# Two narrow attentions in a four-layer network: weighing one tile later, head transposes three, projections four; the residual moved to ScalarE and GpSimd

**Profiler page.** How to read it: one execution, slowest core, us unless ns; L and a number is a source line. 1 busy time by engine, 2 the same in 40 slices (tenths; PEclk the granted TensorE clock), 3 DMA queues, 4 the chain that set the end, 5 groups by cost and what they waited for, 6 DMA issues and landing times. The chain is left out here.

```text
span 1916.2 us, 47327 instructions
## 1 busy us (share of the span) xinstructions
PE 1554.9 (81%) x19231; PEld 1189.2 (62%) x19231; DVE 1200.8 (63%) x2575; ACT 778.5 (41%) x1278; POOL 399.6 (21%) x433
## 2 busy tenths in 40 slices
PE   5899999888357668889668996999689999994195
PEld 4677777643226358567535774888667777773195
DVE  3566666634776963679876886777646666665054
ACT  3444444331463734145411554222244444442063
POOL 0121221200013220222124220000212122222653
PEclk9999999989559769789879998999899999997598
DMA  9000000000000000010001000000020000004124
GB/s 207 2 2 2 3 2 2 3 22 0 13 1 1 1 7 1 1 38 3 2 3 41 2 2 1 1 0 0 12 78 3 2 3 2 3 2 67 54 66 126
DMA packets 58296, 37.38 MB, mean 20 GB/s; under 512 B 15762, under 2 KB 54900, under 8 KB 58100
## 3 DMA queue, kind: packets, MB, share of 16 engines
q1 hardware_dynamic: 55796, 29.82, 6.8%
q0 software_dynamic: 2304, 4.74, 0.7%
HBM read 25.08 MB, written 9.47 MB: 18 GB/s over the span
## 5 line engine op out<-in xcount | busy, mean ns | idle before, releaser
L293 PE MATMUL bank<-ctxT,even 96*128 96x256 f32 x512 | 126.2, 393 | 24.4 <-PEq L48 24.4
L811 PE MATMUL bank<-l2f_xnT,odd 128*128 (+1 forms) x512 | 132.9, 383 | 0.6 <-DVEq L2639 0.6
L310 PE MATMUL bank<-even,ctxT 96*64 96x512 f32 x512 | 124.0, 605 | 0.6 <-ACT l0x_q L421 0.3
L544 POOL TENSOR_TENSOR l0x_prob<-l0x_prob,l0x_share 128x1024 f32<-128x1024 f32 x32 | 60.9, 1904 | 296.7 <-DVE l0x_share L494 296.7
L293 PEld LDWEIGHTS bank<-ctxT,even 96*128 96x128 f32 x512 | 96.1, 198 | 37.7 <-issue 24.8
L544 POOL TENSOR_TENSOR l3x_prob<-l3x_prob,l3x_share 128x1024 f32<-128x1024 f32 x32 | 60.8, 1900 | 272.2 <-DVE l3x_share L494 272.2
L838 ACT ACTIVATE l2f_silu<-bank 128x256 f32<-128x256 f32 x128 | 49.0, 383 | 128.7 <-PE bank L811 128.7
L811 PEld LDWEIGHTS bank<-l2f_xnT,odd 128*128 128x128 f32 x512 | 88.3, 193 | 7.6 <-DVEq L2639 0.8
L826 PEld LDWEIGHTS bank<-odd,l2f_hidden 128*128 128x128 f32 x512 | 76.0, 193 | 19.3 <-DVE l2f_hidden L857 12.0
L826 PE MATMUL bank<-odd,l2f_hidden 128*128 128x128 f32 x512 | 80.3, 280 | 7.8 <-DVE l2f_hidden L857 7.7
L490 DVE TENSOR_REDUCE l0x_total<-l0x_prob 128x16 f32<-128x1024 f32 x32 | 39.0, 1220 | 67.3 <-ACT l0x_prob L430 67.3
(11 more groups left out here) (428 smaller groups left out, 3948.7 us busy)
## 6 DMA issues: line engine op xcount, KB each, us to landing
odd<-in_L_ffn_w SPq DMA_DIRECT2D x2, 1408.0 KB, 8.9
expert_rows<-l3f_blank SPq DMA_DIRECT2D x1, 2580.0 KB, 16.3
l3f_rows<-expert_rows SPq DMA_DIRECT2D x40, 64.5 KB, 1.9
odd<-in_L_ffn_W SPq DMA_DIRECT2D x10, 256.0 KB, 5.5
x<-in_x SPq DMA_DIRECT2D x4, 512.0 KB, 8.4
odd<-in_L_ffn_W SPq DMA_DIRECT2D x1, 2048.0 KB, 9.4
l3f_blank<-expert_results SPq DMA_DIRECT2D x4, 512.0 KB, 6.0
out_x<-x SPq DMA_DIRECT2D x4, 512.0 KB, 3.5
```

The source lines that it names most:

```text
L293: last = pe.matmul(ring[bank][:, e * GT:(e + 1) * GT], wk[:, p * P:(p + 1) * P], k.ctxT[0:C, g * GT:(g + 1) * GT], start=True, stop=True)
L310: last = pe.matmul(ring[b][r * SEQ:(r + 1) * SEQ, :], k.ctxT[0:C, at:at + SEQ], w[:, :, r, :], start=True, stop=True)
L544: pool.tensor_tensor(a.prob[u % 3][:, :, :], a.prob[u % 3][:, :, :], spread(a.share[u % 2][:, :], SEQ), ALU.mult).then_inc(a.prob_ready, 1)
L811: last = pe.matmul(out, self.up[:, e, c * P:(c + 1) * P], moving, start=True, stop=True)
```

**Old kernel.**

| | before |
|---|---|
| median of 3 runs | 1916.81 us (1915.59 to 1921.40) |
| the profiled execution's own time | 1917.91 us |
| its span in the profile | 1916.2 us |
| TensorE (PE) busy | 1554.9 us, 81% |
| VectorE (DVE) busy | 1200.8 us, 63% |
| ScalarE (ACT) busy | 778.5 us, 41% |
| GpSimd (POOL) busy | 399.6 us, 21% |
| weighing matmuls of l2xa, first to last start | 828.8 to 944.0 us |
| weighing matmuls of mlaa, first to last start | 1042.8 to 1167.6 us |

**Reference program.**

```python
def _L2_xattn_ref(x, y, wq, bq, wk, bk, wv, bv, wo, bo):
    q, k, v = heads(x @ wq + bq), heads(y @ wk + bk), heads(y @ wv + bv)   # 16 heads of 8
    scores = jnp.einsum('bqhd,bkhd->bhqk', q, k) / jnp.sqrt(8.0)
    attn = jax.nn.softmax(scores, axis=-1)
    out = jnp.einsum('bhqk,bkhd->bqhd', attn, v).reshape(B, SQ, D_EMBED)
    return out @ wo + bo

def mla(xn, ...):                       # the same, with rotary positions
    scores = jnp.einsum('bqhd,bkhd->bhqk', qq, kk) * scale
    scores = jnp.where(causal[None, None], scores, jnp.finfo(scores.dtype).min)
    probs = jax.nn.softmax(scores, axis=-1)
    y = jnp.einsum('bhqk,bkhd->bqhd', probs, v).reshape(B, S, H)
    return y @ W_o

x = x + _L2_xattn_ref(_layernorm(x), ctx_768, ...)
x = x + _L2_ffn_ref(_layernorm(x), ...)         # x + mla(...), then x + moe(...)
```

**Modification.** narrow_attention gets another order of the work; no arithmetic is added except a copy of the projected tile. TensorE weighs tile t-1 after the transposes of tile t, transposes the heads of t-3 and projects t-4; the head transpose now stands ahead of the scores and the projection ahead of the transposes. probT gets a second buffer. The projection is copied from PSUM to SBUF by ScalarE, GpSimd adds it to the residual, and VectorE keeps the statistics, five tiles behind. VectorE divides and takes statistics ahead of the softmax instead of after it. GpSimd makes the keys four turns ahead in its own order.

```diff
@@ -2136,21 +2136,23 @@
 
         keys = [sb(f"keys{i}", [D, GROUP_HEADS, P]) for i in range(2)]
         prob = [sb(f"prob{i}", [P, H, SEQ]) for i in range(2)]
-        probT = sb("probT", [P, H // 2, P])
+        probT = [sb(f"probT{i}", [P, H // 2, P]) for i in range(2)]
         top = [sb(f"top{i}", [P, H]) for i in range(2)]
         share = [sb(f"share{i}", [P, H]) for i in range(2)]
         heads = [sb(f"heads{i}", [P, D]) for i in range(2)]
         headsT = sb("headsT", [D, P])
+        projection = [sb(f"projection{i}", [P, D]) for i in range(2)]
 
 
         S, T, O, W = k.banks[:, 0:4, 0:GROUP_HEADS * SEQ], k.ps[2], k.r6, k.r7
-        turned_heads, projection = W[:, 0:P], W[:, P:P + D]
+        turned_heads, projected_heads = W[:, 0:P], W[:, P:P + D]
         keys_ready = sem("keys_ready")
         scored, top_ready, shifted = sem("scored"), sem("top_ready"), sem("shifted")
         exp_ready, turned, probT_ready = sem("exp_ready"), sem("turned"), sem("probT_ready")
         weighed, share_ready, heads_ready = sem("weighed"), sem("share_ready"), sem("heads_ready")
         heads_turned, headsT_ready = sem("heads_turned"), sem("headsT_ready")
-        projected, updated, stats_done = sem("projected"), sem("updated"), sem("stats_done")
+        projected, projection_ready = sem("projected"), sem("projection_ready")
+        updated, stats_done = sem("updated"), sem("stats_done")
         block = ctx.enter_context(nc.Block())
         AHEAD = 2
 
@@ -2190,32 +2192,32 @@
                 for p in range(H // 2):
                     for b in range(2):
                         rows = slice(b * SEQ, (b + 1) * SEQ)
-                        last = pe.matmul(O[rows, p * PAIR:(p + 1) * PAIR], probT[:, p, rows],
+                        last = pe.matmul(O[rows, p * PAIR:(p + 1) * PAIR], probT[t % 2][:, p, rows],
                                          nw.v[:, 2 * t + b, p * PAIR:(p + 1) * PAIR], start=True, stop=True)
                 last.then_inc(weighed, 1)
 
             def turn_heads(t):
                 pe.wait_ge(heads_ready, t + 1)
-                after(pe, updated, t)
+                after(pe, projection_ready, t)
                 pe.transpose(turned_heads, heads[t % 2][:, :], k.ident[:, :]).then_inc(heads_turned, 1)
 
             def project(t):
                 pe.wait_ge(headsT_ready, t + 1)
-                pe.matmul(projection, headsT[:, :], wo, start=True, stop=True).then_inc(projected, 1)
+                pe.matmul(projected_heads, headsT[:, :], wo, start=True, stop=True).then_inc(projected, 1)
 
             for u in range(AHEAD):
                 scores(u)
-            for t in range(TILES):
-                turn(t)
+            for t in range(TILES + 4):
+                if t >= 4:
+                    project(t - 4)
+                if t < TILES:
+                    turn(t)
+                if 3 <= t < TILES + 3:
+                    turn_heads(t - 3)
                 if t + AHEAD < TILES:
                     scores(t + AHEAD)
-                if t >= 1:
-                    turn_heads(t - 1)
-                weigh(t)
-                if t >= 1:
-                    project(t - 1)
-            turn_heads(TILES - 1)
-            project(TILES - 1)
+                if 1 <= t <= TILES:
+                    weigh(t - 1)
 
         @block.scalar
         def _(act):
@@ -2228,17 +2230,24 @@
                 act.wait_ge(heads_turned, t + 1)
                 act.copy(headsT[:, :], turned_heads).then_inc(headsT_ready, 1)
 
+            def copy_projection(t):
+                act.wait_ge(projected, t + 1)
+                after(act, updated, t - 1)
+                act.copy(projection[t % 2][:, :], projected_heads).then_inc(projection_ready, 1)
+
             exp(0)
-            for t in range(TILES):
-                act.wait_ge(turned, t + 1)
-                after(act, weighed, t)
-                act.copy(probT[:, :, :], T[:, :, :].rearrange("p a (c q) -> p (a c) q", q=P)).then_inc(
-                    probT_ready, 1)
+            for t in range(TILES + 4):
+                if t >= 4:
+                    copy_projection(t - 4)
+                if t < TILES:
+                    act.wait_ge(turned, t + 1)
+                    after(act, weighed, t - 1)
+                    act.copy(probT[t % 2][:, :, :], T[:, :, :].rearrange("p a (c q) -> p (a c) q", q=P)).then_inc(
+                        probT_ready, 1)
+                if 3 <= t < TILES + 3:
+                    copy_headsT(t - 3)
                 if t + 1 < TILES:
                     exp(t + 1)
-                if t >= 1:
-                    copy_headsT(t - 1)
-            copy_headsT(TILES - 1)
 
         @block.vector
         def _(dve):
@@ -2266,30 +2275,42 @@
                                   share[t % 2][:, :].rearrange("p (c a o) -> p c a o", a=2, o=1).to_broadcast(
                                       [P, H // 2, 2, 8]), ALU.mult).then_inc(heads_ready, 1)
 
-            def update(t):
-                dve.wait_ge(projected, t + 1)
-                dve.tensor_tensor(k.x[:, t, :], k.x[:, t, :], projection, ALU.add).then_inc(updated, 1)
+            def statistics(t):
                 dve.wait_ge(updated, t + 1)
                 dve.bn_stats(k.stats[:, t, :], k.x[:, t, :]).then_inc(stats_done, 1)
 
             for u in range(AHEAD):
                 softmax(u)
-            for t in range(TILES):
+            for t in range(TILES + 5):
+                if 2 <= t < TILES + 2:
+                    divide(t - 2)
+                if t >= 5:
+                    statistics(t - 5)
                 if t + AHEAD < TILES:
                     softmax(t + AHEAD)
-                divide(t)
-                if t >= 1:
-                    update(t - 1)
-            update(TILES - 1)
 
         @block.gpsimd
         def _(pool):
-            for u in range(TILES):
+            def own_keys(u):
                 after(pool, scored, u - 1)
                 kt = nw.k[:, u * P:(u + 1) * P].rearrange("p (a n) -> p a n", a=1).to_broadcast(
                     [P, GROUP_HEADS, P])
                 pool.tensor_tensor(keys[u % 2][:, :, :], kt, spread(nw.own[:, :], P), ALU.mult).then_inc(
                     keys_ready, 1)
+
+            def update(t):
+                pool.wait_ge(projection_ready, t + 1)
+                pool.tensor_tensor(k.x[:, t, :], k.x[:, t, :], projection[t % 2][:, :], ALU.add).then_inc(updated, 1)
+
+            for u in range(4):
+                own_keys(u)
+            for t in range(TILES):
+                if t + 4 < TILES:
+                    own_keys(t + 4)
+                if t >= 4:
+                    update(t - 4)
+            for t in range(TILES - 4, TILES):
+                update(t)
 
 
 def attention2_weights(k):
```

**Outcome.** Run time stayed within half a per cent, up by 0.26%.

The changed kernel took 1921.82 us (median of 22 runs, 1914.41 to 1928.46); the kernel before, in 22 runs beside it, 1915.88 us. The ratio estimated from these runs is 1.0026 with a 95% interval from 1.0015 to 1.0037, so 5.0 us slower (2.9 to 7.1); the two medians themselves lie 5.9 us apart, inside that interval. The kernel is slower, by less than 0.3%.

The account below looks back on a forecast made before the run. Prediction: the single score buffer S bounds both loops after the change (mlaa 4.02 us, l2xa about 3.49 us a tile). Terms -2.5 - 1 + 4 give about +0.5 us, so 1917 us, range 1911 to 1922.5.

Parts of the forecast that it names:

- The sum behind it: Over both loops: -2.5 us from l2xa's loop, -1 from the first tiles, +4 from the ends, about +0.5 us.
- The masked loop stays at 4.02 us.: In mlaa, maximum, subtraction, mask and scores on the single S are left unchanged, so the period stays 4.02 us.
- The unmasked loop goes from 3.58 to about 3.49 us, 2.5 us in all.: In l2xa, later weighing removes TensorE's 0.22 us wait; then S closes the loop: 0.09 us a tile over 28 tiles.
- The first tiles may give 1 us more.: At the loops' first tiles, less work between their scores was estimated to save 1 us more.
- The deferral costs 2 us at each end.: After each loop's last weighing, two more tiles pass the chain one by one: 2 us a stage, 4 in all.
- The strongest way to slower is that the scores are delayed by 0.1 us a tile.: In both loops, new order and ScalarE's extra copy delay scores; 64 tiles plus tails give 1927 us; chance of slower 0.13.

**Why the prediction held, and where its sum was off.**

The forecast was 1917 us in a range of 1911 to 1922.5 and most likely no change beyond 0.3%; measured was 1921.82 us, 5.0 us slower than the kernel before (ratio 1.0026, 1.0015 to 1.0037). The time lay in the range, 0.7 us below its upper end, and the ratio just within 0.3%. The sum behind it was +0.5 us as forecast and +6.7 us by the trace, so that it held is owed to the width of the range as much as to the sum.

Main cause of the loss: at the end of each of the two loops (l2xa without a mask, mlaa with one) three deferred tiles pass one PSUM bank one after another. From VectorE's last maximum to its last statistics this takes 14.4 and 14.5 us where it took 11.9 and 11.0, 6.0 us more in all. With a bank of its own for each of those tiles, a second buffer for the turned heads and the head transposes ahead of the older projections, the two ends took 11.6 us each and the kernel went from 5.0 us slower than the kernel before to 0.6 us faster (-2.9 to +1.5 us, no difference that the runs show).

- **"The masked loop stays at 4.02 us."** Right: 4.02 us from one maximum to the next before and after, 104.54 us for the last 26 such distances in both. Maximum, subtraction, mask and scores share one set of score banks, and the change leaves that chain alone. TensorE's wait in it grew from 0.21 to 0.36 us.
- **"The unmasked loop goes from 3.58 to about 3.49 us, 2.5 us in all."** Right: 3.48 us, and 2.2 us less over 26 tiles. The score banks close the loop now: the scores wait 0.35 us for the subtraction and the maximum 0.24 us for the scores. What held it at 3.58 before is less clear. TensorE's wait of 0.22 us for the copy of the transposed probabilities was not all: with the addition put back on VectorE, and the copy of the turned heads back behind the exponential, the weighing waited for nothing and the period was 3.58 us again. In that run VectorE's own work filled the turn, and a chain through TensorE and ScalarE took 3.58 us as well; which of the two closed the loop was not taken apart.
- **"The first tiles may give 1 us more."** Wrong in sign. The step held that less TensorE work between the first scores makes the first tiles shorter. In the unmasked loop nothing came of it: the first five distances between maxima took 21.59 us against 21.67. In the masked loop TensorE waited 1.78 us in a turn, its granted clock went from 1.00 to 0.50 for about 10 us, and two tiles took 5.5 us instead of 4.02: +2.9 us. The same fall came in a second execution of the changed kernel. With fillers (products whose results are not used) in that loop's first three turns the clock stayed at 1.00 and the five distances were 20.85 us, as before the change. The Trainium skill, TensorE: Matmul & The Clock Gate, Part 1, says that the lower clock is the default and that recent activity releases it; these rows agree.
- **"The deferral costs 2 us at each end."** The mechanism was right and the term too small: 2.5 and 3.5 us. The prediction let two more tiles pass the chain of head transpose, copy, projection and copy of the projection, at about 1 us each. In the masked loop the last updates came 1.75 and 2.05 us apart, since the next head transpose may not write the bank before the older projection is copied out of it. There the last projection also ran at the lower clock, 0.80 us where it took 0.49 before. In the trace of the changed kernel every update by GpSimd reads the copy in SBUF. The Trainium skill, Trainium Kernel Development and Optimization, Key Constraints, says that GpSimd cannot access PSUM; by that an addition on GpSimd needs such a copy, and no run here tries it without.
- **"The strongest way to slower is that the scores are delayed by 0.1 us a tile."** It did not happen: both loops' periods are at or below those before. The kernel became slower by the start of the masked loop and by the two ends alone.

The two losses removed together did not simply add up: the edit of the ends and the fillers of the masked loop gave 1.0000 (0.9991 to 1.0008) of the time before, since there the clock was at half for most of the first 18 us of the stage. With further fillers in both loops, ahead of the first scores too, the clock was full throughout that stage's first tiles, the five distances fell to 19.97 us, and the kernel took 0.9978 (0.9966 to 0.9991) of the time before. What decides when the clock comes up at the start of that stage was not settled.

**What to carry to other kernels.**

Before deferring a consumer, find every limit of the steady loop: here the loop took 3.58 us a tile and the next limit, the score banks, lay only 0.1 us below, so 32 tiles could gain little over 2 us, and the masked loop, closed by its single set of score banks, nothing. Then count the drain: each tile of deferral is passed alone at the end, at the full latency of its chain, unless the deferred tiles have their own buffers. And count the fill: taking work off the first turns can change TensorE's clock there. Here 1.11 us of weighing fell out of one turn, and the lower clock that followed cost 2.9 us.

**What was not expected of the hardware.**

The granted clock fell in the changed kernel although TensorE waited no longer than 1.78 us at a time between 1040 us and the fall; in the stretches from 1041 to 1047 us it was busy 1.89 and 2.33 us of 3. With the fillers, where the clock stayed, it was busy 2.49 and 2.26 us, and in the kernel before 2.38 and 2.26. What the fall cost came back to 0.01 us in a second execution (23.79 us for the five distances in both). With the edit of the ends alone, which leaves the start of the masked loop as the change has it, the clock was at half in one piece from about 1031 to 1051 us, and the five distances took 23.77 us.
